# The order of the queries' squares, the split of the weights and the value products in a cross-attention and mixture-of-experts kernel

**Profiler page.** How to read it: one execution, slowest core, us unless ns; L and a number is a source line. 1 busy time by engine, 2 the same in 40 slices (tenths; PEclk the granted TensorE clock), 3 DMA queues, 4 the chain that set the end, 5 groups by cost and what they waited for, 6 DMA issues and landing times.

```text
span 153.3 us, 2356 instructions; the slowest of 8 cores (151.8 to 153.3 us)
## 1 busy us (share of the span) xinstructions
PE 141.5 (92%) x917; PEld 97.1 (63%) x917; DVE 122.8 (80%) x160; ACT 98.7 (64%) x101; POOL 1.5 (1%) x16
## 2 busy tenths in 40 slices
PE   6299969989899799999999999999999999999992
PEld 1134546766567377777777777777777777777682
DVE  0401899988998888999998989898998989899341
ACT  3003669086999579994958869494958859490210
POOL 2000000000000000000000000000000000000000
PEclk9999999999999999999999999999999999999999
DMA  4999999999400899999999999999999999600001
GB/s 123 209 247 297 315 344 340 306 329 338 199 0 4 250 274 284 323 331 342 338 331 340 363 334 334 327 349 344 340 342 349 342 321 323 254 0 0 0 0 53
DMA packets 6277, 39.23 MB, mean 256 GB/s; under 512 B 692, under 2 KB 892, under 8 KB 2044
## 3 DMA queue, kind: packets, MB, share of 16 engines
q1 hardware_dynamic: 6268, 39.10, 78.3%
HBM read 38.90 MB, written 0.20 MB: 255 GB/s over the span
## 4 chain that ended last, share of the span: by engine, by line
PE 67%; DVE 13%; DMA 7%; issue 5%; ACT 4%; SPq 1%; ACTq 0%
PE g_bank L946 20%; PE u_bank L946 20%; PE y_bank L967 18%; DMA ck<-in_ck 7%; PE at_bank L957 2%; DVE ms L549 2%; PE acc_bank L856 2%; DVE wv_lo L635 1%; PE s_bank L837 1%; ACT probs L424 1%; DVE kn L574 1%; ACT k_t L410 1%; PE lg_bank L996 1%; PE g_bank L996 1%; DVE k_stack L592 1%
## 5 line engine op out<-in xcount | busy, mean ns | idle before, releaser
L540 DVE TENSOR_TENSOR w_lo<-raw,w_hi 128x2048 fp32r<-128x2048 f32 x33 | 74.5, 2282 | 0.1
L382 ACT ACTIVATE w_hi<-raw 128x2048 fp32r<-128x2048 f32 x31 | 57.3, 1913 | 0.0
L510 ACT ACTIVATE a_hi<-at_bank 128x400 fp32r<-128x400 f32 x11 | 5.6, 506 | 25.1 <-PE at_bank L957 25.1
L967 PE MATMUL y_bank<-w_hi,a_hi 128*100 128x512 f32 x40 | 15.8, 395 | 0.0
L967 PE MATMUL y_bank<-w_hi,a_lo 128*100 128x512 f32 x40 | 15.7, 394 | 0.0
L967 PE MATMUL y_bank<-w_lo,a_hi 128*100 128x512 f32 x40 | 15.7, 392 | 0.0
L946 PE MATMUL u_bank<-w_hi,h_hi 128*100 128x512 f32 x44 | 14.4, 408 | 0.0
L946 PE MATMUL g_bank<-w_hi,h_hi 128*100 128x512 f32 x44 | 13.9, 396 | 0.3 <-ACT h_hi L493 0.3
L946 PE MATMUL g_bank<-w_lo,h_hi 128*100 128x512 f32 x44 | 13.7, 394 | 0.0
L946 PE MATMUL g_bank<-w_hi,h_lo 128*100 128x512 f32 x44 | 13.7, 393 | 0.0
L946 PE MATMUL u_bank<-w_lo,h_hi 128*100 128x512 f32 x44 | 13.7, 393 | 0.0
(11 more groups left out here) (143 smaller groups left out, 194.9 us busy)
## 6 DMA issues: line engine op xcount, KB each, us to landing
raw<-in_w_moe SPq DMA_DIRECT2D x33, 1024.0 KB, 16.1
ck<-in_ck SPq DMA_DIRECT2D x4, 448.0 KB, 11.4
w_q<-in_w_qv SPq DMA_DIRECT2D x2, 512.0 KB, 7.1
w_v<-in_w_qv SPq DMA_DIRECT2D x2, 512.0 KB, 14.7
head_sb<-in_head SPq DMA_DIRECT2D x1, 352.0 KB, 4.1
out<-x SPq DMA_DIRECT2D x2, 100.0 KB
```

Of the source, the lines that this page charges most:

```text
L382: nc.scalar.activation(part(u, 0)[:, :, :], raw[raw_index(u)][:, :, :], ACT.Copy).then_inc(hi_made, 1)
L510: nc.scalar.activation(a_parts[j % 2][0][:, :, :].rearrange("p k t -> p (k t)"), at_bank[:, j % 2, 0:FT * N], ACT.Copy).then_inc(a_hi_made, 1)
L540: nc.vector.tensor_tensor(part(u, 1)[:, :, :], raw[raw_index(u)][:, :, :], part(u, 0)[:, :, :].bitcast(F32), ALU.subtract).then_inc(lo_mad ...
L967: last = nc.tensor.matmul(y_bank[0:N, :], a_parts[j % 2][a][:, f, :], part(u, b)[:, f, :], start=(j == 0 and f == 0 and n == 0), stop=(j = ...
```

**Timings so far.**

| what | value |
|---|---|
| time, median of 3 runs | 154.74 us (154.34 to 154.84) |
| the profiled execution, its own time | 155.4 us |
| its span on the slowest core (core 1) | 153.3 us |
| spans of the 8 cores | 151.8 to 153.3 us |
| granted clock of TensorE | 0.998 to 1.0 of full speed |
| busy on the slowest core: TensorE (PE) | 141.5 us (92%) |
| VectorE (DVE) | 122.8 us (80%) |
| ScalarE (ACT) | 98.7 us (64%) |

**Reference program.**

```python
x = x + cross_attention(layernorm(x), context, Wq, Wk, Wv)   # x: 8 x 100 x 512, context: 8 x 361 x 512
x = x + moe(layernorm(x), gate_w, w_gate, w_up, w_down)      # 16 experts of width 352, the best 6 weighted

def cross_attention(x, context, Wq, Wk, Wv):                 # 32 heads of width 16
    q = x @ Wq.T
    kv = concatenate([context @ Wk.T, context @ Wv.T])       # read as (head, 16, 2): k is kv[..., 0], v is kv[..., 1]
    q, k = rmsnorm(q), rmsnorm(k)                            # t * rsqrt(mean(t * t) + 1e-6) for each head
    return softmax(q @ k.T / 4) @ v
```

**Patch.** Three things are reordered; no operation is added or taken away. On ScalarE and VectorE the queries' squares and sums stand ahead of the key weights' first parts, the Newton steps behind the context's second low part, and the value weights' first parts ahead of the queries' stack. On TensorE the first halves of two value tiles and the last half of the third keys' product come before the queries' transposes. The five warm products, which multiply zeros, wait for x.

```diff
@@ ScalarE
             context_hi(0)
+            squares(0)
             key_weights_hi(0)
-            squares(0)
             rsqrt_guess(0)
             context_hi(1)
             key_weights_hi(1)
             squares(1)
+            value_weights_hi(0)
             query_hi()
             rsqrt_guess(1)
-            value_weights_hi(0)
             value_weights_hi(1)
@@ VectorE
             context_lo(0)
+            sums(0)
             key_weights_lo(0)
-            sums(0)
+            context_lo(1)
             newton_steps(0)
+            key_weights_lo(1)
             normed(0)
-            context_lo(1)
-            key_weights_lo(1)
             sums(1)
+            value_weights_lo(0)
+            newton_steps(1)
             query_lo()
-            newton_steps(1)
-            value_weights_lo(0)
             value_weights_lo(1)
             normed(1)
             key_parts(1)
@@ TensorE
+            pe.wait_ge(head_in, 16)
             keep_warm(5, at_bank[:, 1, :])
             pe.wait_ge(xn_made, 1)
-            pe.wait_ge(head_in, 16)
...
             project_k(1, range(KT // 2, KT))
             pe.wait_ge(id16_made, 1)
+            project_k(2, range(KT // 2, KT))
+            project_v(0, range(KT // 2))
+            project_v(1, range(KT // 2))
             stack_transposes(0)
-            project_k(2, range(KT // 2, KT))
-            project_v(0)
-            project_v(1, range(KT // 2))
+            project_v(0, range(KT // 2, KT))
             stack_transposes(1)
             project_v(1, range(KT // 2, KT))
```

**Effect.** The edit cost 0.56% of the run time.

The changed kernel is slower: median 156.05 us of 20 runs, against 154.89 us of 20 runs of the kernel before beside it; the ratio is 1.0056, with a 95% interval of 1.0035 to 1.0077.

The account below looks back on a forecast made before the run. VectorE was taken to set the pace from 14 to 35 us, so only its idle moments could be won: 0.39 us won, 0.1 us lost in tighter hand-overs, 0.3 us off 154.74 gives 154.4 us, range 153.7 to 155.1.

Parts of the forecast that it names:

- TensorE is ahead of VectorE's chain: From 14 to 35 us VectorE sets the pace; TensorE, ahead of it, waits 1.4 us for the key weights' second low part.
- what it gains it waits again: TensorE gets the key weights' second low part some 1.0 us earlier, but waits that time again at the stack transposes.
- the value halves: On TensorE, value products placed before the queries' transposes only fill time it would otherwise wait; no gain in time counted.
- The way to a slower kernel that the prediction did name: Query product ends late; squares, now ahead of key weights, hold up ScalarE and VectorE by 0.8 us: 155.2 us; slower 0.16.
- VectorE's chain: From 14 to 35 us no VectorE operation goes away, only idle moments can be won: 0.39 us, less 0.1 us lost.
- VectorE's first wait for ScalarE's guess of the inverse root: Between the queries' sums and the first Newton step: 0.39 us should vanish, as the context's second half goes between them.
- The second one: VectorE's second wait for a guess of ScalarE, at the sums of keys 1 and 2, 0.4 us at most: untouched.
- The warm products' cost: At the start: 2.31 us of products begin near 4.9 us, when x lands, and end near 7.2 us.
- the x transposes behind them: They could start at 6.35 us, but come 0.8 us later, behind the warm products.
- The query product: 6.48 us from 7.93 us before: starts later, reaches the faster pace sooner, ends within 0.4 us of before.
- The queries' transposes: On TensorE they move from 23.77 us to about 26.7 us.
- The squares of the third keys behind them: On ScalarE behind the queries' transposes: end near 29.2 us, just ahead of the sums at 29.30 us.

**Why the prediction was wrong.**

Forecast: 154.4 us, 0.3 us faster. Measured: 0.56% slower, 156.05 us, outside the range of 153.7 to 155.1 us.

**The main cause.** The change makes TensorE wait 1.5 us in one piece ahead of the first scores, on all eight cores, where it waited 0.5 to 0.6 us before. In the profile the granted clock falls behind that wait from 2.4 to 1.2 GHz for some 3.5 us on one core, and a mean clock of some 0.988, the mark of one such fall, stands in 26 of 144 records, one record being one core in one execution (2 of 192 before). A core with it ends at a median of 153.8 us instead of 152.0 us. The slowest of eight cores sets the time. At a chance of 26/144 = 0.18 for one core, 1 - 0.82^8 = 0.80 of the executions should have at least one; 14 of 18 had (0.78). Three runs show that it is this wait. The changed kernel with products of zeros put in 4 us earlier, so that the wait was 0.9 us, had no fall in 80 records and a ratio to the kernel before of 0.9993 (0.9971 to 1.0014). The kernel before with 0.93 us of value products left out, so that it had the wait of 1.5 us and nothing else of the change, had 4 falls in 32 records and a ratio of 1.0040 (1.0024 to 1.0056). The changed kernel with the warm products at their old place kept the wait, had 11 falls in 72 records and a ratio of 1.0060 (1.0034 to 1.0086). In the profiled executions of the changed kernel and of three kernels derived from it or from the kernel before, all with this wait of 1.5 us, five cores had a fall, and each began 1.3 to 1.7 us after the end of this wait.

**The size of one fall.** In the profiled execution core 0 (with a fall) finishes the second keys' stack at 34.11 us and begins to write the second layer norm's input at 53.07 us, 18.96 us later; core 4 (without) at 33.70 and 51.36 us, 17.66 us later. The fall costs 1.3 us between the two; before 34 us core 0 was 0.4 us late, with a query product that ended at 14.39 us and a wait of VectorE of 0.70 us for the queries' squares; behind 53 us both take 100.5 us. That adds up to the 1.7 us between their spans, 153.6 and 151.9 us. Over the executions the medians with and without a fall lie 1.8 us apart in the changed kernel, and 0.9 to 1.4 us in the three others with this wait; why they differ is not shown.

**Where the wait comes from.** TensorE is ready for the scores when it has done the second keys of V, which follow the transposes of the first keys' stack; ScalarE's copies release the scores. The first keys' stack, TensorE's transposes of it and the first scores, on core 1 before and on core 0 after:

```profile
28.96 0.43 DVE L594 COPY k_stack<-k_stack 128x1024 f16<-128x1024 f16 x1
30.42 1.07 PE L815 MATMUL tr_bank<-id,k_stack 128*128 128x128 f16 x16
33.49 0.36 PE L837 MATMUL s_bank<-q_t,k_t 64*128 64x100 f16 x8 [0.53 <-ACT k_t L410]
```

```profile
28.11 0.43 DVE L594 COPY k_stack<-k_stack 128x1024 f16<-128x1024 f16 x1
28.60 1.07 PE L815 MATMUL tr_bank<-id,k_stack 128*128 128x128 f16 x16
32.64 0.36 PE L837 MATMUL s_bank<-q_t,k_t 64*128 64x100 f16 x8 [1.51 <-ACT k_t L410]
```

Before, on core 1, the stack was ready at 29.39 us and TensorE, still busy with V, came to it at 30.42 us, 1.03 us late. After, on core 0, it was ready at 28.54 us and TensorE took it at 28.60 us. The scores were released 4.10 us behind the stack in both, for ScalarE makes its copies only behind the guess that VectorE's sums release. So TensorE's last 1 us of being ahead turned into idle time: 0.53 + 1.03 - 0.06 = 1.50 us, and 1.51 us was measured.

**The step that failed.** The prediction said that TensorE is ahead of VectorE's chain, that what it gains it waits again "at the stack transposes", and that the value halves only fill that time. The gain is indeed waited again, but in one piece ahead of the scores (the wait at the second keys' transposes stayed 0.3 us), and a wait on an engine off the critical path was taken to cost nothing: the sum has no term for the clock, and the clock gave the loss of 0.56%. The way to a slower kernel that the prediction did name, a late query product whose squares hold up both other engines by 0.8 us, is real on some cores but is not that loss: it was also there in the kernel with the wait cut to 0.9 us, at a ratio of 0.9993.

**What held and what did not.**
- VectorE's chain got shorter by nearly what was said. From its first context part to the end of the second keys' stack it took 20.28 us before; after, 19.6 to 20.7 us over the eight cores, median 20.04 us: 0.24 us won, against 0.3 us forecast. VectorE's first wait for ScalarE's guess of the inverse root, 0.39 us, is gone on all cores. The second one, 0.42 us, stayed.
- That gain hardly reached the end: core records without a fall have a median span of 152.0 us, against 152.1 us before. Without falls the change is worth 0.1 us by this measure, too little for the runs to tell from nothing. One reason shows in the profiles of the changed kernel with products of zeros, once four of them 4 us ahead of the wait and once six in the wait itself; no clock fell there, but on 6 of 16 cores VectorE waited 0.5 to 1.2 us for the queries' squares, behind a query product that ended at 14.2 to 14.8 us, their chain took 20.5 to 21.2 us, and the slowest core of each, with a span of 152.8 and 152.9 us, was one of them. The queries' squares ahead of the key weights shorten the chain on most cores and lengthen it on those where the query product is late, and the slowest core sets the time.
- The warm products' cost was too high in the forecast. They ended later, but the x transposes behind them, expected 0.8 us late, began at 5.8 to 6.7 us, median 6.3 us, where they had begun at 5.3 to 6.4 us, median 5.8 us: 0.5 us late.
- The query product ended at 12.6 to 14.4 us before and at 12.9 to 14.4 us after, 0.4 us later in the median (forecast: within 0.4 us). It started later but did not run faster, as was expected of it: it took 5.8 us before and 5.9 us after, in the median. On core 0 it ended at 14.39 us, and VectorE waited 0.70 us for the squares (0.41 us on one other core, no such wait on the rest): the risk named in the prediction came about on two cores, and gave 0.4 us of the slowest core's 1.7 us.
- The queries' transposes moved to 25.5 to 26.2 us, 26.7 us forecast. The squares of the third keys behind them cost VectorE no wait: its two sums there took 1.34 us together, on core 0 as on core 1 before.

**What stays open.** The length of one wait does not decide alone. Before, core 4 waited 1.66 us at 19.5 to 21.2 us for the key weights' low part, and its clock stayed at 1.00 there; TensorE was busy 1.34 us of the 3 us from 19 to 22 us, as little as in the stretches of 31 to 34 us that led to falls. Three more cores had such a wait near 20 us and a clock of 1.00 behind it: core 6 before (1.51 us), and two cores of the kernel before with TensorE's new order alone (1.52 and 1.60 us). At a chance of 0.18 four cores without a fall come about in 0.82^4 = 0.45 of cases, so they alone don't show that this place is safer; only 2 falls in 192 records of the kernel before point that way. Where those 2 lay is not known. TensorE's order put back, with the other new orders kept, gave a wait of 3.1 us at another place, falls in 26 of 32 records and a ratio of 1.0197; so the longer wait brought more falls, but with the place changed too, no rule follows from three lengths.

The Trainium skill, page "TensorE: Matmul & The Clock Gate", section "HAM oscillation — how this bites in real kernels", tells of a kernel whose TensorE drops to the lower rate while it waits for transfers, so that its next group starts slow. With that the traces here agree in kind, the granted clock 0.50 behind the wait; here the wait was for a copy by ScalarE.

**What to carry to other kernels.**

Idle time of TensorE is not free because the engine is off the critical path: when a reorder lets it run ahead, look for where the waits gather, and keep each one short; here 0.9 us ahead of the scores brought no fall in 80 records. If no work can be moved into the wait, products of zeros may help: here four of them, some 4 us ahead of it, brought the time back to that of the kernel before (ratio 0.9993). When the slowest of several cores counts, a mishap with a chance of 18% on one core comes in about four executions of five, so read the clock of every core over many executions, and not one profile.

**What the runs showed of the hardware.**

- In four kernels with a wait of 1.5 us ahead of the scores, 26 of 144, 11 of 72, 4 of 32 and 8 of 32 core records had a fall of the granted clock, 49 of 280 together. With 0.9 us and 0.2 us there it was 0 of 80 and 0 of 16, and 2 of 192 in the kernel before, with 0.5 to 0.6 us. With a wait of 3.1 us at another place it was 26 of 32.
- Cores with the same program and almost the same pause differ, and the core that falls changes from execution to execution. The Trainium skill, "TensorE: Matmul & The Clock Gate", section "What's actually happening", says that the gate judges on a schedule of its own, which does not start with the kernel; differences such as those between core 0 and core 4 agree with that, and no run here shows the schedule itself.
- The fall can come late. On core 0 TensorE had begun to work again at 32.64 us, and the clock fell at 33.9 us; on all five profiled cores with a fall behind 1.5 us it came 1.3 to 1.7 us after the end of the wait. Behind the wait of 3.1 us the clock fell on three of eight cores 0.2 to 0.6 us before TensorE began again, and on the other five 0.1 to 1.2 us after. It is the work behind the pause that pays: the same sixteen transposes took 1.89 us on core 0 and 1.07 us on core 4, where the clock did not fall.
